# Weights loaded by SyncE behind the maxima rows, split in later slots; two queues for batch 0

**Trace summary.** One profiled execution on the slowest core, in us unless ns is written; L12 is line 12 of the kernel. 1 busy time (PEld: TensorE's weight loads), 2 busy tenths in 40 slices (PEclk: granted clock), 3 DMA queues, 4 the chain that ended last, 5 costly groups with the idle time before them and its releaser, 6 DMA issues.

```text
span 237.4 us, 5320 instructions
## 1 busy us (share of the span) xinstructions
PE 219.9 (93%) x2036; PEld 167.2 (70%) x2041; DVE 177.2 (75%) x357; ACT 146.1 (62%) x220; POOL 137.3 (58%) x176
## 2 busy tenths in 40 slices
PE   7785778979999999999999999999999999979995
PEld 3332435555778797879787978797879786959995
DVE  7696398999859995999689977997598624545583
ACT  6112676575689477956895598559754976644140
POOL 6743379383648844895389628971865097442710
PEclk9999689999999999999999999999999999999999
DMA  4689933744413261345225432423112000000101
GB/s 133 229 285 336 348 94 134 226 138 119 165 37 135 93 202 52 110 139 169 79 81 170 127 121 48 161 74 132 23 50 71 0 26 3 22 25 0 43 6 44
DMA packets 19394, 26.40 MB, mean 111 GB/s; under 512 B 1993, under 2 KB 12841, under 8 KB 19113
## 3 DMA queue, kind: packets, MB, share of 16 engines
q1 hardware_dynamic: 18360, 23.30, 30.3%
q10 hardware_dynamic: 1008, 2.76, 3.3%
HBM read 11.01 MB, written 2.10 MB: 55 GB/s over the span
## 4 chain that ended last, share of the span: by engine, by line
PE 68%; DVE 11%; DMA 6%; POOL 6%; issue 4%; ACT 3%; SPq 0%; POOLq 0%
PE ff L767 19%; PE ff L787 11%; PE od L714 10%; PE st L702 8%; PE ff L799 6%; PE smax L689 4%; PE od L722 3%; DVE nmax L380 3%; DMA w2t<-in_w 3%; DMA w1t<-in_w 2%; PE od L729 2%; DVE qk L374 2%; POOL parts L259 2%; PE tr L750 2%; POOL w2l L336 1%
## 5 line engine op out<-in xcount | busy, mean ns | idle before, releaser
L563 ACT ACTIVATE P<-st 128x1024 f32<-128x1024 f32 x64 | 66.1, 1033 | 48.3 <-PE st L702 46.2
L380 DVE TENSOR_REDUCE nmax<-smax 128x4 f32<-128x1024 f32 x56 | 68.4, 1222 | 22.3 <-PE smax L689 21.9
L254 POOL TENSOR_TENSOR mv<-mv,power 128x1 f32<-128x1 f32 x32 | 19.1, 598 | 55.0 <-DVE mv L362 55.0
L767 PE MATMUL ff<-xnTh,w1h 128*128 128x256 f32 x128 | 38.0, 297 | 1.0 <-DVE y L478 1.0
L702 PE MATMUL st<-qkst 64*128 64x256 f32 x256 | 33.0, 337 | 6.0 <-ACT P L563 3.4
L767 PE MATMUL ff<-xnTh,w1l 128*128 128x256 f32 x128 | 36.0, 281 | 0.0
L767 PE MATMUL ff<-xnTl,w1h 128*128 128x256 f32 x128 | 35.9, 281 | 0.0
L272 POOL TENSOR_TENSOR hidL<-hid,hidH 128x1024 fp32r<-128x1024 f32 x13 | 31.0, 2384 | 7.2 <-DVE hidH L440 6.3
L702 PEld LDWEIGHTS st<-qkst 64*128 64x128 f32 x256 | 19.7, 190 | 20.6 <-issue 8.0
L596 ACT ACTIVATE hid<-ff,b1t 128x256 f32<-128x256 f32 x64 | 26.1, 479 | 12.1 <-PE ff L767 12.0
L787 PE MATMUL ff<-w2h,hidH 128*128 128x256 f32 x124 | 32.0, 291 | 0.0
(11 more groups left out here) (81 smaller groups left out, 375.6 us busy)
## 6 DMA issues: line engine op xcount, KB each, us to landing
qkst<-parts SPq DMA_DIRECT2D x48, 256.0 KB
xv<-in_xv SPq DMA_DIRECT2D x16, 256.0 KB, 2.9
qk<-in_qk SPq DMA_DIRECT2D x15, 256.0 KB, 3.1
out<-y SPq DMA_DIRECT2D x16, 128.0 KB, 2.8
w1t<-in_w ACTq DMA_DIRECT2D x1, 1024.0 KB, 5.1
w2t<-in_w ACTq DMA_DIRECT2D x1, 1024.0 KB, 6.6
qkst<-mhigh SPq DMA_DIRECT2D x16, 8.0 KB
qkst<-mlow SPq DMA_DIRECT2D x16, 8.0 KB
```

Source lines behind the costliest of these rows:

```text
L254: pool.tensor_tensor(mv[:, b % 2, 11:12], mv[:, b % 2, 10:11], power[:, 0:1], ALU.pow).then_inc(s_rstd, 1)
L380: dve.tensor_reduce(nmax[:, c % 2, :, :, j].rearrange("p a e -> p e a"), (ff if c in WIDE and j % 2 else smax)[:, :, :, :], AX.X, ALU.max, ...
L563: act.activation(P[:, b % 2, j, :, :, :].rearrange("p e a l -> p (e a l)"), st[:, :, :, :].rearrange("p e a l -> p (e a l)"), ACT.Exp, sca ...
L767: mm = pe.matmul(ff[:, u // 2 % 2, u % 2, :], w[:, a, e, m * 128:(m + 1) * 128], xs[:, i % 2, a, :], start=a == 0 and n == 0, stop=a == LC ...
```

**Old kernel.**

| what | value |
|---|---|
| time, median of 3 runs | 240.17 us |
| the profiled execution's own time | 239.23 us |
| its span in the trace | 237.4 us |
| TensorE (PE) busy | 219.9 us (93%) |
| VectorE (DVE) busy | 177.2 us (75%) |
| ScalarE (ACT) busy | 146.1 us (62%) |
| GpSimd (POOL) busy | 137.3 us (58%) |
| DMA, mean | 111 GB/s |
| chain that ended last, by engine | PE 68%, DVE 11%, DMA 6%, POOL 6% |
| in it: `w2t` and `w1t` loads | 3% and 2% |

**Task.**

```python
q = layernorm(x); k = v = ctx                     # (16, 128, 256)
qh, kh, vh = [t.reshape(B, 8, 16, 256) for t in (q, k, v)]
sm = softmax(einsum('bhdq,bhdl->bhql', qh, kh) / sqrt(16))
x  = x + gamma * einsum('bhql,bhdl->bhdq', sm, vh).reshape(x.shape)
z  = layernorm(x)
e  = argmax(softmax(z @ Wg.T))                    # per row, 2 experts
out0 = gelu(z @ W0a.T + b0a) @ W0b.T + b0b        # 256 -> 512 -> 256
out1 = relu(z @ W1a.T + b1a) @ W1b.T + b1b
x  = x + where(e == 0, out0, out1)
```

**Patch.**

`w1`, `w2` and the small inputs are issued by SyncE: `gamma`, `wg` and `w1` behind the maxima rows of batch 1, `w2` and the biases behind those of batch 2. ScalarE makes `w1h` in slots 6 and 7 and `w2h` in slots 10 and 11; GpSimd makes `w1l` and `w2l` in quarters in slots 8 to 15. The second stack copy and the high maxima row of batch 0 go on ScalarE's queue. The low part of the maxima of batch 0, two steps of GpSimd's prologue and the adding of b2 (one batch later) change places.

```diff
+            def load_weights(step):
+                if step == 0:
+                    sp.dma_start(gam[:, :], gamma.partition_broadcast(128)).then_inc(s_small, 16)
+                    sp.dma_start(wgb[:, :, :]..., wg.partition_broadcast(128)).then_inc(s_small, 16)
+                    sp.dma_start(w1t[:, :, :, :]..., w1).then_inc(s_w1, 16)
+                if step == 1:
+                    sp.dma_start(w2t[:, :, :]..., w2).then_inc(s_w2, 16)
+                    sp.dma_start(bias[:, :, :]..., b2.partition_broadcast(128)).then_inc(s_bias, 16)
+                    sp.dma_start(b1t[:, :], b1).then_inc(s_bias, 16)
...
-            sp.wait_ge(s_k0lo, 1)
-            stack_copy(sp, 0, 1)
...
-            max_rows(0)
+            max_row(0, 1)
...
                 if b + 1 < B:
-                    max_rows(b + 1)
+                    for n in range(2):
+                        max_row(b + 1, n)
+                if b < 2:
+                    load_weights(b)
...
             # GpSimd
             rstd(0, mv1, 1, s_var1, s_rstd1)
+            rstd(1, mv1, 2, s_var1, s_rstd1)
             pool.wait_ge(s_k0hi, 1)
             pool.tensor_tensor(parts[:, 0, 3, :], qk[:, 0, 1, :], parts[:, 0, 2, :], ALU.subtract)...
-            rstd(1, mv1, 2, s_var1, s_rstd1)
...
-            fill(pool, 3)
-            low(2)
...
+            low(2)
+            fill(pool, 3)
...
-                if n in (-1, 1):
-                    half = (n + 1) // 2
-                    pool.tensor_tensor(w1l[:, half, :, :], w1t[:, half, :, :], w1h[:, half, :, :], ALU.subtract)...
-                if 2 <= n < 4:
-                    half = slice((n - 2) * HM, (n - 1) * HM)
-                    pool.tensor_tensor(w2l[:, half, :], w2t[:, half, :], w2h[:, half, :], ALU.subtract)...
...
                 if j == 2 and b >= 2:
                     masks(b - 2)
-                    add_bias(b - 2)
+                if j == 2 and b >= 3:
+                    add_bias(b - 3)
+                if 8 <= n < 12:
+                    half, e = divmod(n - 8, EXPERTS)
+                    pool.wait_ge(s_w1h, half + 1)
+                    pool.tensor_tensor(w1l[:, half, e, :], w1t[:, half, e, :], w1h[:, half, e, :], ALU.subtract)...
+                if 12 <= n < 16:
+                    units = slice(2 * (n - 12), 2 * (n - 11))
+                    pool.wait_ge(s_w2h, (n - 12) // 2 + 1)
+                    pool.tensor_tensor(w2l[:, units, :], w2t[:, units, :], w2h[:, units, :], ALU.subtract)...
...
             # VectorE
-                if (k == 0 and b < 4 or k == 1 and b >= 4) and 1 <= c <= B:
+                if (k == 0 and b < 4 or k == 1 and b >= 4) and 2 <= c <= B:
                     max_parts(c - 1)
+                if n == PAIRS - 1 - LEAD:
+                    max_parts(0)
...
-                if n == PAIRS:
-                    gate_row()                           # now inside gate(0), slot 9
...
             # ScalarE
+            act.wait_ge(s_k0lo, 1)
+            act.wait_ge(s_hi, 1)
+            stack_copy(act, 0, 1)
             high(1)
             high(2)
-            act.wait_ge(s_stk[2], stacked(2))
-            act.dma_start(w1t[:, :, :, :]..., w1).then_inc(s_w1, 16)
...
                 if n == PAIRS - 1 - LEAD:
                     copy_max(0)
+                    act.wait_ge(s_mhi, 1)
+                    row_copy(act, 0, 0)
-                if n in (-2, 0):
+                if n in (6, 7):
                     act.wait_ge(s_w1, 16)
...
-                    if n == -2:
-                        act.dma_start(w2t[:, :, :]..., w2).then_inc(s_w2, 16)
-                if 1 <= n < 3:
+                if n in (10, 11):
                     act.wait_ge(s_w2, 16)
...
-                if n == -2:
-                    act.dma_start(wgb[:, :, :]...) and gam, bias, b1t likewise
```

More of the change, by code:

```diff
@@ L129, in build @@
         s_st = [sem(f"s_st{n}") for n in range(2)]
-        s_const, s_ones, s_zeros, s_wgd, s_vones = map(
-            sem, ("s_const", "s_ones", "s_zeros", "s_wgd", "s_vones"))
+        s_const, s_ones, s_zeros, s_bias, s_wgd, s_vones = map(
+            sem, ("s_const", "s_ones", "s_zeros", "s_bias", "s_wgd", "s_vones"))
         s_fill = [sem(f"s_fill{n}") for n in range(4)]
@@ L167, in stack_copy, with row_copy @@
                           parts[:, c % 2, qp:kp + 1:kp - qp, :].bitcast(F32)).then_inc(s_stk[s], 16)
+        def row_copy(eng, c, n):
+            row, s = (HIGH_ROW, LOW_ROW)[n], place(c, 4)
+            eng.dma_start(qkst[row:row + 65:64, s, :, 0, :].bitcast(F32),
+                          (mhigh, mlow)[n][:, c % 2, :].bitcast(F32)).then_inc(s_mst[s], 16)
         def stacked(c):
@@ L202, in stacks, with max_row @@
                     stack_copy(sp, c, r)
[L204 to L210, removed]
+            def max_row(c, n):
+                sp.wait_ge((s_mhi, s_mrow)[n], c + 1)
+                row_copy(sp, c, n)
+            def load_weights(step):
+                if step == 0:
+                    sp.dma_start(gam[:, :], gamma.partition_broadcast(128)).then_inc(s_small, 16)
+                    sp.dma_start(wgb[:, :, :].rearrange("p a c -> p (a c)"), wg.partition_broadcast(128)).then_inc(s_small, 16)
+                    sp.dma_start(w1t[:, :, :, :].rearrange("p a e f -> p (a e f)"), w1).then_inc(s_w1, 16)
+                if step == 1:
+                    sp.dma_start(w2t[:, :, :].rearrange("p u l -> p (u l)"), w2).then_inc(s_w2, 16)
+                    sp.dma_start(bias[:, :, :].rearrange("p e l -> p (e l)"), b2.partition_broadcast(128)).then_inc(s_bias, 16)
+                    sp.dma_start(b1t[:, :], b1).then_inc(s_bias, 16)
             def store(b):
@@ L283, in add_bias @@
                 if b == 0:
-                    pool.wait_ge(s_small, 64)
+                    pool.wait_ge(s_bias, 32)
                 else:
@@ L328, in _ @@
                     pad_values(0)
-                if n in (-1, 1):
-                    half = (n + 1) // 2
-                    pool.wait_ge(s_w1h, half + 1)
-                    pool.tensor_tensor(w1l[:, half, :, :], w1t[:, half, :, :], w1h[:, half, :, :], ALU.subtract).then_inc(s_w1l, 1)
-                if 2 <= n < 4:
-                    pool.wait_ge(s_w2h, n - 1)
-                    half = slice((n - 2) * HM, (n - 1) * HM)
-                    pool.tensor_tensor(w2l[:, half, :], w2t[:, half, :], w2h[:, half, :], ALU.subtract).then_inc(s_w2l, 1)
                 if b < 0:
@@ L344, in _ @@
                     masks(b - 2)
-                    add_bias(b - 2)
+                if j == 2 and b >= 3:
[3 more added lines that the diff above has]
+                    pool.wait_ge(s_w1h, half + 1)
+                    pool.tensor_tensor(w1l[:, half, e, :], w1t[:, half, e, :], w1h[:, half, e, :], ALU.subtract).then_inc(s_w1l, 1)
+                if 12 <= n < 16:
+                    units = slice(2 * (n - 12), 2 * (n - 11))
+                    pool.wait_ge(s_w2h, (n - 12) // 2 + 1)
+                    pool.tensor_tensor(w2l[:, units, :], w2t[:, units, :], w2h[:, units, :], ALU.subtract).then_inc(s_w2l, 1)
             rstd(B - 2, mv2, B - 1, s_var2, s_rstd2)
             masks(B - 2)
+            add_bias(B - 3)
             low_hidden(LAST - 1, 0)
@@ L402, in residual @@
                 if b == 0:
-                    dve.wait_ge(s_small, 64)
+                    dve.wait_ge(s_small, 32)
                 dve.wait_ge(s_xv[b % XV], 16 * (b // XV + 1))
@@ L422, in gate @@
             def gate(b):
+                if b == 0:
+                    dve.tensor_tensor(wgd[:, :], wgb[:, 0, :], wgb[:, 1, :], ALU.subtract).then_inc(s_wgd, 1)
+                    dve.wait_ge(s_wgd, 1)
                 dve.wait_ge(s_xn, b + 1)
-                if b == 0:
-                    dve.wait_ge(s_wgd, 1)
                 dve.tensor_tensor_reduce(out=gate_prod[:, :], in0=xn[:, b % 2, :], in1=wgd[:, :], scale=1.0,
@@ L479, in final @@
                                          in1=yt[:, t, :], op0=ALU.mult, op1=ALU.add).then_inc(s_y, 1)
-            def gate_row():
-                dve.wait_ge(s_small, 64)
-                dve.tensor_tensor(wgd[:, :], wgb[:, 0, :], wgb[:, 1, :], ALU.subtract).then_inc(s_wgd, 1)
             dve.memset(onesb[:, :], 1.0).then_inc(s_ones, 1)
@@ L608, in _ @@
             act.activation(parts[:, 0, 1, :], qk[:, 0, 0, :], ACT.Copy).then_inc(s_hi, 1)
+            act.wait_ge(s_fill[0], 2)
+            act.wait_ge(s_k0lo, 1)
+            act.wait_ge(s_hi, 1)
+            stack_copy(act, 0, 1)
             high(1)
             high(2)
-            act.wait_ge(s_stk[2], stacked(2))
-            act.dma_start(w1t[:, :, :, :].rearrange("p a e f -> p (a e f)"), w1).then_inc(s_w1, 16)
             for n in range(-LEAD, SLOTS):
@@ L619, in _ @@
                         if b == 4:
-                            act.wait_ge(s_small, 64)
+                            act.wait_ge(s_bias, 32)
                         for u in range(4):
@@ L626, in _ @@
                     copy_max(0)
-                if n in (-2, 0):
```

(16 more changed lines are left out.)

**Predicted.** TensorE was taken to bound the kernel from the first FFN product on, VectorE mostly before it. Gains of 2.2 and 3.7 us less 1.6 us given back make 4.3 us: 240.17 to 235.9 us, range 233.0 to 239.2.

**Effect.** Run time went down by 3.0%.

The changed kernel takes 233.14 us (median of 4 runs, 232.91 to 233.26) against 240.15 us for the kernel before, measured with it; the ratio is 0.9695 with a 95% interval of 0.9647 to 0.9742, so 7 us less. The profiled execution took 232.91 us with a span of 231.1 us. That of before had 237.4 us, so the two traces show 6.3 us of the difference. The rest is no other stage: the profiled execution of before, 239.23 us, was 0.9 us faster than its median, that of after 0.2 us.

A forecast was written before the change was run, and what follows sets the result against it.

The forecast's parts named there:

- What bounds where: Whole kernel: TensorE sets the end from the first FFN product on, so 4.3 us gained before it carries whole.
- The start of slot 0: Before the first scores: row issued 0.5 us earlier, 2.0 to 2.5 us to scores without weight traffic; 2.2 us sooner.
- Slots 0 to 7: First eight score slots: 2.0 us each instead of 2.46, without early conversion, splitting or stretched q normalisation; 3.7 us less.
- The give-back by GpSimd's quarters: Slots 8 to 15: eight GpSimd quarters delay reciprocal roots and stretch normalisations, 0.2 us each, 1.6 us lost.
- The other side: Slots 8 to 15: GpSimd's queue falls behind, q paths wait, 7 us lost, end at 241.5 us; no separate chance.

**Why the prediction was right in direction and too small.**

**The main cause.** The kernel is 7 us faster mainly because in the first seven slots no maxima row that the scores wait for, and no exponential, stands behind the FFN weights any longer, so TensorE neither idles long there nor falls to its lower clock. With the changed kernel's loads only moved ahead of the maxima rows of batches 1 and 2, the row of batch 1 kept TensorE idle for 4.6 us, the clock was at 0.50 from 28 to 32 us, and the kernel took 238.28 us (ratio to before 0.9888, against 0.9695 for the change). With all six loads issued early on ScalarE's queue and the splitting left late it took 239.75 us: nearly no gain. In the kernel before, the traces show the same pattern in other places: 2.5 us of idle time for the row of batch 0, and the first exponential held to 24.73 us by the wait for w1 and five issues; slots 0 and 1 then took 3.1 and 3.0 us, where they take 1.6 after. A smaller part, 1.1 us in slot 4, goes with the splitting: one q normalisation took 2.06 us beside it and takes 0.40 now. The Trainium skill, page "DMA: Bandwidth & Descriptors", section "Queues, rings and completion order", says that each DMA engine consumes the descriptors of one ring in their order and takes turns between the rings of different queues. The order within a queue agrees with the trace: the 8 KB row needed over 6 us (24.14 to 30.68) behind weights of its own queue, at a DMA share of 1.0, and at most 2.2 us (23.83 to 26.04) with no weights in front. Taking turns did not make it quick: with weights in flight on the other queue and three stack copies ahead of it on its own it needed 6.1 us. How much of that either queue made was not separated.

**What bounds where: right.** The prediction took the stretch from the first FFN product on as TensorE's, and any gain before it as carried whole to the end. TensorE is busy 23.89 of 24.00 us there before and after, and the 6.2 us by which slot 16 comes sooner is the 6.3 us between the spans.

**The start of slot 0: right mechanism, too small.** Forecast was 2.2 us, with the row issued 0.5 us sooner; measured 3.24 us. The issue moved by 1.81 us (18.64 to 16.83), and the traces show three reasons. One q normalisation that ran beside GpSimd's memset had taken 1.90 us and took 0.41. The issue of w1 in ScalarE's queue (16.96 to 17.30) had stood ahead of the copy that makes the high part, which began at 17.34, 0.74 us after the transposed maxima were there; after the change it begins 0.04 us after them. And the row's low part no longer stood behind a maxima reduction. The wait from issue to scores fell from 4.04 to 2.61 us, a little over the estimate of 2.0 to 2.5.

**Slots 0 to 7: size nearly right, reasons incomplete.** Forecast was 3.7 us; measured 3.36 us (6.60 - 3.24). It was put down to the missing conversions and the stretched normalisation. The normalisation is there, with 1.1 us in slot 4. The other 4.0 us were gained in slots 0 to 3, from the held exponential and the low clock, whose price was never stated as a term although the clock of 0.79 had been named. The gain from slot 0 to slot 6 was 5.1 us, and 1.8 us of it went back between slots 7 and 8. There ScalarE's conversion of w1 stands ahead of the copy on which TensorE waits. Where w1 had been loaded earlier, that stretch took 2.63 us instead of 3.62, so 1.0 us goes with the late arrival of w1 and of what else SyncE's queue holds there. The prediction had no such term, neither in ScalarE's queue nor for the late load.

**The give-back by GpSimd's quarters: the step that failed.** Forecast was 0.2 us for each of eight quarters, 1.6 us in all, because VectorE had no slack in slots 8 to 15. Measured: these slots took 0.39 us longer (19.25 against 18.86 us), and with the subtractions left out altogether the kernel took 233.07 us instead of 233.14. So by the medians the quarters cost less than 0.1 us, and what makes the 0.39 us is open: without the subtractions these slots took 19.43 us. A full VectorE was no proof that GpSimd was near it: GpSimd is busy 15.93 of the 21.00 us from 35 to 56 us with the quarters, 9.36 without, and VectorE's busy time is the same. The change also took away a cost that the prediction left out. Before, the adding of b2 ran beside the q normalisations of slots 11 and 15, which took 0.89 and 0.88 us; after it, with b2 added a batch later, they took 0.56 and 0.61 us, each begun some 0.1 us before a quarter ended, and without the quarters 0.40 and 0.75 us. What that saved in time was not tried. The Trainium skill, page "Advanced Engine Details and Errata", section "Mode Summary", states that the second port of VectorE is shared with GpSimd, so that GpSimd's instructions and VectorE's two-port ones block each other. The 0.41 us and 1.90 us of one normalisation, alone and beside a memset of GpSimd, agree; whether it ran in a two-port mode no run here shows.

**The sum.** Forecast 2.2 + 3.7 - 1.6 = 4.3 us; the traces give 3.24 + 3.36 - 0.39 = 6.2 us. The remaining 0.7 to 0.8 us of the medians' 7.0 us is no term of it: the profiled execution of before was 0.9 us faster than the median to which the forecast was applied. Against the forecast the start of slot 0 brought 1.0 us more, slots 0 to 7 brought 0.3 us less, and the give-back was 1.2 us smaller.

**The other side (GpSimd's queue falling behind, 241.5 us): not borne out.** VectorE's q normalisations wait 2.7 us in all for GpSimd's reciprocal roots, 2.6 us before, and those of x 2.5 us in both. GpSimd's queue does run late, its last two quarters at 56.70 and 59.19 us, when slot 16 has begun, but from 50 to 70 us TensorE waits for neither. By the prediction's own terms (5.9 us gained, 7 us lost) this case would have ended at 241.3 us.

**The two queues for batch 0, and the rest of its prologue: little by themselves.** With only these changes the kernel took 239.55 us, 0.8 us less than before. The row of batch 0 was issued 1.57 us sooner and the first scores came 1.38 us sooner, but ScalarE's queue still held the first exponential, and slot 1 came 1.04 us later. In the changed kernel, with the weights out of the way, the sooner row is part of the 3.24 us at slot 0; what the kernel would take with the late loads and the old prologue was not tried.

**Open.** The transfers were moved early with the splitting left late, never the other way round. That ScalarE's hold alone, without weights in flight beside the rows, would cost as much as before was not tried. Nor was another place for w1's conversion, so the 0.8 us that the late w1 leaves of the 1.8 us lost ahead of slot 8 are put down to it from the traces alone.

**What to carry to other kernels.**

Issue a large load right behind the small transfer that the next stage waits for, never ahead of it, and see that it has landed before the next such transfer is due. A second queue did not protect the small one here. Then look at who uses the large load first: with w1 issued late, some 1.0 us was lost ahead of slot 8. In a stage where TensorE just keeps its clock, price a new wait at its length and at the slower work after it. An engine at 95% does not make its neighbour's extra work costly: look at the neighbour's own busy share and at who waits for it, and price what the move takes away from other places too.

**What the runs showed of the hardware.**

- From issue to use an 8 KB transfer took 6.5 us with over a megabyte of weights ahead of it on its own queue, and 6.1 us with weights on another queue and 0.75 MB of stack copies on its own, while 330 to 380 GB/s were moved. With one megabyte in flight on the other queue it took 4.0 and 4.2 us, and with no weights in flight 2.6 us or at most 2.2.
- After idle times of 4.1 and 4.6 us ahead of slot 4 the granted clock was 0.55 and 0.67 in the mean over two slots, which took 7.10 and 5.95 us instead of 4.46. After an idle time of 1.6 us at the same place it stayed at 1.00.
- In the changed kernel the chain of the work that ended last names the row of batch 2 with its whole flight, 5.56 us, though TensorE waited only 0.38 us for it. A long piece of the chain is not its price:

```profile
30.15 5.56 DMA qkst<-mlow
35.71 0.04 issue
35.75 0.50 PE st L710 x4
```
